# Cosine products between rounds of the X3 loop, and another order of ScalarE's work at the start of a group in two attention layers

## What was changed

In the cosine block the X3 loop of VectorE is cut in pieces: before the products of a group it runs to a fixed round (11, 24, 37, 50, 58, then the end), and after each chunk's products it runs one further round. The products write to other buffers. In the first attention layer, ScalarE builds a group's first factors before it evicts the last chunk of the group before, and scales the own rows of the group's first chunk before it copies the two waiting output rows, one of which moves into the group's loop. In the second layer `norm_chunk` of the group before moves behind the first factors and own rows.

```diff
-        def x3_dve(dve):
+        def x3_dve(dve, start, end):
             def body(i, us):
 ...
-            pairs(nc.vector, X3CH, body, v)
+            if end - start == 1:
+                body(start, range(min(U, X3CH - 2 * start)))
+                return
+            if start == 0:
+                body(0, range(2))
+            first, links = max(start, 1), v.n
+            with nc.vector.Fori(first, end) as i:
+                v.base, v.n = (i - first) * U + links, 0
+                body(i, range(2))
+            v.base, v.n = 0, links + (end - first) * U

-        def dots_dve(dve, products, chunks):
-            start = v.n
-            with nc.vector.Fori(chunks[0], chunks[1]) as i:
 ...
+        def dots_dve(dve, products, i):
+            cols = slice(i * NC, i * NC + NC)
+            for tmp, a, b, _ in products:
+                done = dve.tensor_tensor(tmp[:, :, :], a[:, cols, :], b[:, cols, :], ALU.mult)
+            v.link(done)
+            for tmp, _, _, to in products:
+                done = dve.tensor_reduce(to[:, cols], tmp[:, :, :], AX, ALU.add)
+            v.link(done)

 # first attention layer, ScalarE
                     logits_act(act, s1, n)
                     merged_act(act, s1, n)
+                    act.wait_ge(s1.exps, 2 * n + 2)
+                    factors_act(act, s1, start, start)
                     if n:
                         turned_chunk(start - 1)
-                        row_chunk(start - 2)
-                        row_chunk(start - 1)
-                    act.wait_ge(s1.exps, 2 * n + 2)
-                    factors_act(act, s1, start, start)
                     act.wait_ge(s1.args, 3 * n + 3)
                     own_chunk(start)
+                    if n:
+                        row_chunk(start - 2)
                     for i in range(start, end - 1):
                         factors_act(act, s1, i + 1, start)
                         own_chunk(i + 1)
                         turned_chunk(i)
-                        if i > start:
+                        if i:
                             row_chunk(i - 1)

 # second attention layer, ScalarE
                     merged_act(act, s2, n)
-                    if n:
-                        norm_chunk(start - 1)
                     act.wait_ge(s2.exps, 2 * n + 2)
                     factors_act(act, s2, start, start)
                     act.wait_ge(s2.args, 3 * n + 3)
                     own_chunk(start)
+                    if n:
+                        norm_chunk(start - 1)

 # cosine block, VectorE
+        X3_CUTS = (11, 24, 37, 50, 58)
 ...
-                x3_dve(dve)
+                products = ((n_c[0], xr, xr, tops[0]), (n_c[1], xc, xc, tops[1]), (n_in[0], xr, xc, heads[0]))
+                at, x3_rounds = 0, (X3CH + 1) // 2
                 for n, (start, end) in enumerate(groups):
+                    to = X3_CUTS[n] if n < len(X3_CUTS) else x3_rounds
+                    if at < to:
+                        x3_dve(dve, at, to)
+                        at = to
                     dve.wait_ge(s_got[n], got_done(n, 5))
-                    dots_dve(dve, ((n_sq[0], xr, xr, tops[0]), (n_sq[1], xc, xc, tops[1]), (n_in[0], xr, xc, heads[0])),
-                             (start, end))
+                    for i in range(start, end):
+                        dots_dve(dve, products, i)
+                        if at < x3_rounds:
+                            x3_dve(dve, at, at + 1)
+                            at += 1
```

## The program it belongs to

```python
x = _layernorm(x + _L0_gnn_ref(x, ...))   # gated sum over edges
x = _layernorm(x + _L1_gnn_ref(x, ...))   # two attention layers (gat_layer, 2 heads), one after the other
x = _layernorm(x + _L2_gnn_ref(x, ...))   # cosine attention
x = _layernorm(x + _L3_gnn_ref(x, ...))   # messages with edge features, linear layer

# attention: softmax over the edges of a destination (and a loop on itself)
e = jnp.exp(logits - m[dst]); a = e / s[dst]
out = segment_sum(h[src] * a[:, :, None], dst)

# cosine attention, over the same edges
xn = x * rsqrt(sum(x * x, -1) + eps)
att = beta[0] * sum(xn[row_index] * xn[col_index], -1)
e = exp(att - m[row_index]); alpha = e / max(denom[row_index], 1e-16)
out = segment_sum(alpha[:, None] * x[col_index], row_index)
```

## Baseline

| | before |
|---|---|
| median of 3 runs | 3591.15 us (3590.56 to 3596.0) |
| the profiled execution's own time | 3587.35 us |
| its span | 3585.5 us |
| VectorE (DVE) busy | 2253.2 us (63%) |
| ScalarE (ACT) busy | 1172.6 us (33%) |
| GpSimd (POOL) busy | 2333.2 us (65%) |
| TensorE (PE) busy | 1175.5 us (33%) |

### Its profile

One profiled execution on the slowest core, in us unless ns is written; L12 is line 12 of the kernel. 1 busy time (PEld: TensorE's weight loads), 2 busy tenths in 40 slices (PEclk: granted clock), 3 DMA queues, 4 the chain that ended last, 5 costly groups with the idle time before them and its releaser, 6 DMA issues. The chain is left out here.

```text
span 3585.5 us, 33479 instructions
## 1 busy us (share of the span) xinstructions
PE 1175.5 (33%) x5638; PEld 870.0 (24%) x5638; DVE 2253.2 (63%) x4830; ACT 1172.6 (33%) x3423; POOL 2333.2 (65%) x2220
## 2 busy tenths in 40 slices
PE   0555555472122055633552000000000008882221
PEld 0444444362122044521221000000000006661221
DVE  4877777577577477836995333336884436557553
ACT  0666666421223145513552222221000006551110
POOL 6777777777772577327752777774027767772777
PEclk9877877755555555556876555555555559785555
DMA  2677777642111144424662555552001117771000
GB/s 49 204 220 216 222 220 217 202 131 59 42 45 40 41 123 134 122 67 121 201 187 81 151 154 152 153 148 79 0 19 34 48 49 223 218 224 45 18 18 17
DMA packets 247009, 420.84 MB, mean 117 GB/s; under 512 B 75747, under 2 KB 83251, under 8 KB 245677
## 3 DMA queue, kind: packets, MB, share of 16 engines
q1 hardware_dynamic: 176014, 354.96, 32.3%
q0 software_dynamic: 70912, 65.07, 9.2%
HBM read 185.19 MB, written 236.81 MB: 118 GB/s over the span
## 5 line engine op out<-in xcount | busy, mean ns | idle before, releaser
L230 POOL DMA_INDIRECT edge_rows<-x_rows,norm_s x400 | 431.6, 1079 | 141.1 <-issue 121.3
L804 PE MATMUL banks<-ident,cross_in 125*65 125x125 f32 (+4 forms) x26 | 11.2, 431 | 1145.5 <-DVE cross_in L827 751.6
L246 POOL DMA_INDIRECT out_dram<-n_out,scat_i x200 | 224.1, 1120 | 129.0 <-DVE n_out L2145 67.0
L246 POOL DMA_INDIRECT x_rows<-r_x,src_scat_i x200 | 222.6, 1113 | 125.5 <-DVE r_x L2050 63.4
L804 PEld LDWEIGHTS banks<-ident,cross_in 125*65 125x65 f32 (+4 forms) x26 | 3.9, 150 | 1151.1 <-DVE cross_in L827 753.9
L634 DVE TENSOR_REDUCE n_var<-n_sq 125x8 f32<-125x512 f32 x125 | 85.7, 686 | 306.9 <-ACT n_sq L648 306.8
L230 POOL DMA_INDIRECT edge_rows<-in_x_dram,dst_i x200 | 221.0, 1105 | 60.9 <-issue 60.9
L907 DVE TENSOR_TENSOR_SCAN x_t<-x_t 125x144 f32<-125x144 f32 x500 | 202.1, 446 | 82.5 <-ACT x_t L898 74.7
L230 POOL DMA_INDIRECT tops<-norm_rows,src_i x200 | 208.4, 1042 | 68.9 <-issue 67.4
L246 POOL DMA_INDIRECT norm_rows<-edge_rows,scat_i x200 | 208.7, 1043 | 67.9 <-issue 64.5
L230 POOL DMA_INDIRECT edge_rows<-x_rows,key_i x200 | 198.8, 994 | 77.4 <-issue 60.6
(11 more groups left out here) (451 smaller groups left out, 4685.5 us busy)
## 6 DMA issues: line engine op xcount, KB each, us to landing
h_rows<-r_h SPq DMA_DIRECT2D x125, 462.0 KB
x_rows<-r_x SPq DMA_DIRECT2D x125, 241.5 KB
x_rows<-r_x SPq DMA_DIRECT2D x125, 224.0 KB
r_x<-x_rows SPq DMA_DIRECT2D x125, 224.0 KB
x_rows<-n_out SPq DMA_DIRECT2D x125, 224.0 KB
n_in<-in_x_dram SPq DMA_DIRECT2D x100, 224.0 KB
x_mixed_edge_rows<-e_dup SPq DMA_DIRECT2D x50, 448.0 KB
r_x<-x_rows SPq DMA_DIRECT2D x50, 241.5 KB
```

Of the source, the lines that this page charges most:

```text
L230: g.indirect_dma_start(out=to[:, j, :], out_offset=None, in_=table, in_offset=bass.IndirectOffsetOnAxis(ap=idx[:, j:j + 1], axis=0)).then_ ...
L246: g.indirect_dma_start(out=table, out_offset=bass.IndirectOffsetOnAxis(ap=idx[:, j:j + 1], axis=0), in_=frm[:, j, :] if len(frm.shape) == ...
L804: pe.transpose(crossings["bank"][0:cols, 0:rows], frm, ident[0:rows, 0:rows]).then_inc(s_tout, 1)
```

## A guess before measuring

The X3 loop was taken as bound by its round trip through DMA and ScalarE, not by VectorE. Terms 82 + 16 + 8 = 106 us, 3591 to 3485 us, with 8 chances in 10 for 3462 to 3512 us.

## Measured

The kernel now needs 3.1% less time.

The changed kernel takes 3484.91 us, median of 4 runs (3471.53 to 3500.07), beside 3593.57 us for the kernel before (median of 4); the ratio is 0.9686, with a 95% interval from 0.9652 to 0.972. The span of the profiled execution is 3469.7 us (3585.5 before); that execution was the fastest of the four, 3471.53 us, so the spans differ by somewhat more (115.8 us) than the medians (108.7 us).

The account below looks back on a forecast made before the run.

Parts of the forecast that it names:

- A round gets no longer: X3 loop of the cosine block: a chunk's products, 4.33 us, overrun the first gap by about 1 us without lengthening rounds.
- Two chunks stay behind the gathers: Cosine block: the last group's two chunks follow the gathers; products end at about 2489 us, not 2571: 82 us off.
- First attention layer: First attention layer: most of VectorE's 30.7 us wait for ScalarE's factors goes, but gathers bind in some groups: 16 us less.
- Second attention layer: Second attention layer: VectorE's wait for ScalarE's factors is 10.8 us, nearly all of it once; 8 us less.
- The fear that VectorE's work would hold GpSimd up: Cosine block: 400 gathers each 0.3 us slower; with later evictions' stalls 120 us against 106, 3605 us; chance of slower 0.02.

## Afterwards

### Why the prediction was right in its sum, and which of its steps missed

The main cause: in the X3 loop of the cosine block VectorE mostly waits for a chunk to be loaded and squared (306.8 us in a stretch of 625.0 us), and 23 of the 25 chunks of products that used to run alone behind the loop now run in these waits. With this part of the change alone the stretch to the end of the products fell from 625.0 to 534.7 us, that is by 90.3 us, where the whole change shortened the profiled span by 115.8 us. With the products put back behind the loop, but as fixed instructions for each chunk and with the new buffers, it took 611.2 us.

- **A round gets no longer: right.** The reading was that 3.4 us of idle time ahead of a round's first row sum and 1.8 us ahead of its second would take up a chunk's products. In the changed kernel the first gap is full, 1.14 us of the second are left in the round read, and the woven rounds take 8.11 us on average (8.13 us before). With the products done twice they took 10.53 us: of the second helping of 3.8 us, 2.4 us made the round longer, so a round has room for one helping and about 1.4 us more.
- **Two chunks stay behind the gathers: right, the term sized 5 us low.** 82 us were forecast and 86.7 us measured. Up to 10 us of delay were granted to GpSimd's gathers under a busier VectorE; the forecast end of the products, 2489 us, holds some 7 of them beside two chunks at 4.33 us. Counted from the start of the block, the gathers ended only 2.6 us later than before, which lies within their spread from profile to profile. The two chunks took 7.7 us, as a chunk takes 3.83 us in its new form. Against that, 1.5 us that the sum did not have passed between the last gather's instruction and the first product that waits for it.
- **First attention layer: the term of 16 us was too small, 25.0 us measured.** The mechanism held: the waits for factors vanished, and a part came back as waits for gathers (15.6 us before, 30.5 us after, so 14.9 us; 14.7 us were allowed for). But the waits there were 40.7 us in five groups, not 30.7. With the new order in this layer alone the kernel took 3565.18 us, beside 3591.52 us for the kernel before, and the layer was 25.2 us shorter.
- **Second attention layer: this step was wrong.** 8 us were forecast from "10.8 us, nearly all of it once". The trace had been cut at 1530 us, while the first layer runs to 1589 us; the long wait, 10.05 us, ends at 1532.28 us and belongs to the first layer's last group. The second layer had 0.8 us of such waits to lose. In the changed kernel it took 358.1 us with its new order, and 358.1 us with its old order where the first layer alone was changed.

That the two attention terms together, 24 us, came out at the measured 23.8 us was luck: the wait put into the wrong layer was still counted. The near-exact total, 3484.91 us for 3485, owes something to chance as well: in the profiles the three changed stretches lost 110.5 us where the sum had 106, and the four runs spread over 29 us.

The fear that VectorE's work would hold GpSimd up did not come true: 400 gathers took 518.2 to 521.7 us in the three profiles with products woven in, and 515.8 to 519.8 us in the three without. The Trainium skill, "SBUF — State Buffer", section "Who interferes with whom", says that a VectorE instruction with two inputs in SBUF gets in the way of a GpSimd instruction that reads SBUF but not of one that only writes it. The products have both inputs in SBUF, and no hold-up of the gathers stands out of that spread; how much of SBUF a gather's instruction reads, no run here shows.

### What to carry to other kernels

A loop bound by a round trip has room for other work of the waiting engine: measure the idle time in one round at each of its waits, and put in a piece that fits, behind the instruction that releases the next load. Then ask which stream ends last once the work is hidden; here it was the gathers, and they set what was left to gain. When waits are summed by stage, take the borders from an instruction that opens each stage: a stretch cut by eye put a quarter of the first layer's waits into the second.

### What the hardware showed that was not expected

The same three products and three row sums took 4.33 us a chunk in a loop with an index, and 3.83 us as fixed instructions that write the products to other buffers, although each instruction lasts as long as before (0.69 us on average for the products in both). The difference is idle time of VectorE. In the loop it idled 10.3 us in the 24 gaps between chunks and 3.4 us between products and row sums. With fixed instructions behind the loop of rounds these were 0.8 and 0.9 us, and the stretch was 13.8 us shorter. The loop and the buffers changed together, so which of the two made the gaps is not shown.

GpSimd's gathers kept their pace while VectorE's busy time went from 36 to 60 us in 100: 77 gathers in 100 us after, 81 in 103 us before, and over all 400 no difference beyond the spread of 515.8 to 521.7 us.
